# Reordering the written instruction lists of a two-layer decoder on one Trainium2 core

## The chip, the cores and the metric

The kernel runs on one core of a Trainium2 chip. The metric is the device time of one execution in microseconds (us), lower is better. Each time is that of a whole execution, the input loads and the output stores included.

## The reference, cut to what matters

The reference is a decoder of two layers with post-normalisation over 8 sequences of 256 tokens of 256 features. Each of six blocks adds its result to its input and normalises the sum.

```python
x = _layernorm(x + _L0_attn_ref(x, L0_attn_W_qkv, L0_attn_W_out))        # 16 heads of 64, rotary, windows of 128 keys and the window before
x = _layernorm(x + _L0_xattn_ref(x, ctx_1024, ctx_1024, ...))            # cross-attention, 16 heads of 64, all 256 keys
x = _layernorm(x + _L0_ffn_ref(x, L0_ffn_weight))                        # Hadamard transform, 4-bit activations, ternary weight
x = _layernorm(x + _L1_attn_ref(x, L1_attn_w_qkv, L1_attn_w_out))        # linear attention, 16 heads of 16, elu + 1, running sums
x = _layernorm(x + _L1_xattn_ref(x, ctx_1024, ctx_1024, pad_mask, subsq_mask, ...))  # cross-attention, 16 heads of 16, masks
x = _layernorm(x + _L1_ffn_ref(x, L1_ffn_w1, L1_ffn_w3, L1_ffn_w2))      # 8 experts, each takes 32 tokens of every sequence, width 704
```

## The kernel before, in words

**Stages.** The first five blocks are done one sequence n at a time, the experts at the end over all sequences (16 steps, each one expert on 128 tokens). A sequence passes through these stages, whose names are those of the lists: load.x and load.c (transposes of the input and of the context), qkv0.r0 to r7 and v0 to v3 (projections, the r ones with rotary), the eight head pairs of the first attention (a0 to a7), out0 and nx (output projection and normalised sum), tx (transpose of x), qkvx.0 to 11, the pairs x0 to x7 of the cross-attention, outx and nq, tq, quant (Hadamard product, then the quantiser), tf, ffn and n1, t1, qkv1.0, qkv1.1 and qkv1.v, elu and f1 (the features), tl.q and tl.k (their transposes), linkv, lin.0 and lin.1, lout and `to` (linear attention with its division), tp (transpose of the divided result), out1 and ny, ty, qkvy.q, k and v, the pairs y0 to y7, outy and nz, whose result goes to a scratch in DRAM. Of an expert step mx is the transpose of its tokens, mg.0 to mg.2 the gate and up products, md the down product and mz the normalisation. A head pair has up to five tokens: s (scores on TensorE, masked maximum on VectorE, exponentials on ScalarE), n (reciprocal of the row sum on VectorE, part of the scaling on GpSimd), m (the other part of the scaling, on VectorE), p (transposes of the probabilities on TensorE, copied out by ScalarE) and o (product with the values, copied out by VectorE).

**Order.** What each engine does when is written out by hand, as four texts of words: PE_ORDER (L54), ACT_ORDER (L124), DVE_ORDER (L158) and POOL_ORDER (L209), for TensorE, ScalarE, VectorE and GpSimd, with 1001, 641, 993 and 273 words. A word such as `2:s.x0@62` is the sequence, the stage, and, for TensorE, the PSUM bank of each group that the entry fills. The lists weave sequences together: the first layer of sequence n+1 (its front) runs between the entries of the second layer of sequence n. Each engine walks its own list in order and waits on semaphores. `entry_of` (L232) reads a word, `plan` (L283) counts the fills of each of the 8 banks in TensorE's order, and `ranks` (L299) gives each value that an engine hands on its place in that engine's list, so the semaphore values follow from the lists. `check_slots` (L329) and `check_moe` (L346) hold the conditions under which an order is allowed: among them, that the three slots of the ring of probabilities (p_ring) and the buffers of two pairs are free in time.

**Banks.** A TensorE entry first claims its banks: it waits until all that the last fill of each wanted bank held has been read, and until its operands have been read out of their banks.

```python
def claims(eng, n, wanted, operands=()):
    count = {}
    for places, past in ((wanted, 1), (operands, 2)):
        for stage, name in places:
            b = bank_of(n, stage, name)
            c = PLACE[(n, stage, name)][1] + past
            if b not in count or c > count[b][0]:
                count[b] = (c, stage, name, past)
    for b, (_, stage, name, past) in count.items():
        eng.wait_ge(drained[b], PLACE[(n, stage, name)][1] + past)
```

**Array shapes.** Most TensorE entries use the whole array (128*128 in the profile). s.x uses 64*128, s.a, s.y and lin 32*128, o.a, o.x and the narrow last tile of mg.2 128*64, o.y and lout 128*32, and the last tile of md 64*128.

**SP's queue.** SP issues the loads and stores in a fixed order (L663). For each sequence n it waits until x has been added into the scratch buffer (xby), loads x and the mask of sequence n+2, waits for nz of sequence n, issues its four stores, and then loads the context of sequence n+2 into the buffer that nz's sum occupied. load.c of sequence n+2 waits for that load.

**Lines.** On TensorE: L1267 all transposes of activations, L1273 the products, L1348, L1361 and L1371 the scores s.x, s.a and s.y, L1388 the transposes of p, L1403 o.y, L1409 o.a and o.x, L1293 the transpose of the ternary weight. On ScalarE: L917 to L921 the exponentials, L932 the copies of p, L941 the ELU, L958 the copy of mx. On VectorE: L1038 the normalisation of x, L1067 the division, L1118 the masked maximum, L1130 the reciprocal (n), L1136 the scaling (m), L1144 the copy of o, L1182 f1, L1198 the triangular mask of lin, L1225 the gated product. On GpSimd: L818 its part of the scaling.

Of the kernel before, what the change touches and what calls it, by code (L numbers as in the profile page):

```python
# [58 lines left out]
0:qkvx.5@4 0:qkvx.6@0 0:s.x0@51 0:qkvx.7@7 0:s.x1@36 0:qkvx.8@2 0:qkvx.9@4 0:s.x2@05 0:p.x0@71 0:qkvx.10@3 0:s.x3@62 0:p.x1@47 0:qkvx.11@1 0:s.x4@05
1:qkv0.v2@3 0:o.x0@4 0:p.x2@76 0:o.x1@1 0:s.x5@20 0:p.x3@45 0:o.x2@3 0:s.x6@76 0:p.x4@14 0:s.x7@53 0:o.x3@2 0:o.x4@0 1:qkv0.v3@1 0:p.x5@47 1:s.a2@2605  # L60
0:p.x6@31 0:o.x5@4 0:p.x7@72 0:o.x6@6 1:s.a4@3015 0:o.x7@4 1:p.a2@76 0:outx@2 1:p.a3@30 1:s.a6@4157 1:o.a2@6 1:p.a4@23 1:o.a3@0 1:p.a5@41 0:tq@6
1:s.a0@5723 0:quant@6 1:o.a4@0 1:p.a6@54 1:o.a5@1 1:p.a7@75 1:o.a6@4 0:tf@6 1:o.a7@7 0:ffn@5 1:p.a0@26 1:o.a0@3 0:t1@0 1:p.a1@52 0:qkv1.0@6 0:qkv1.1@1
0:qkv1.v@4 1:o.a1@7 1:out0@3 0:tl.q@0 0:tl.k@5 0:linkv@2 0:lin.0@6147 0:lin.1@3502 1:tx@6 1:qkvx.0@1 1:qkvx.1@4 0:lout@67 1:qkvx.2@3 0:to@50 1:qkvx.3@2
1:qkvx.4@1 0:tp@4 1:qkvx.5@6 0:out1@7 1:qkvx.6@3 1:s.x0@50 1:qkvx.7@2 1:s.x1@14 0:ty@6 1:qkvx.8@7 0:qkvy.q@3 0:qkvy.k@5 0:qkvy.v@2 1:qkvx.9@0 1:s.x2@61
1:p.x0@47 1:qkvx.10@3 1:s.x3@52 1:p.x1@04 1:qkvx.11@7 1:s.x4@61 2:load.x@3 1:o.x0@0 1:p.x2@45 1:o.x1@7 1:s.x5@23 1:p.x3@60 1:o.x2@1 1:s.x6@45 1:p.x4@76
1:s.x7@01 1:o.x3@2 1:o.x4@3 2:qkv0.r0@7 1:p.x5@64 0:s.y0@2530 2:qkv0.r1@1 1:p.x6@76 1:o.x5@4 1:p.x7@25 2:qkv0.r2@1 0:s.y2@3760 1:o.x6@4 0:p.y0@25
# [8 lines left out]
3:qkv0.r3@4 1:s.y4@0736 1:o.y0@5 1:p.y2@12 1:o.y1@4 2:outx@0 1:p.y3@71 1:s.y6@2365 1:o.y2@4 1:p.y4@07 1:o.y3@1 3:qkv0.r4@2 1:p.y5@30 1:o.y4@6 1:p.y6@75
2:tq@4 3:qkv0.r5@1 1:o.y5@2 1:p.y7@63 1:o.y6@0 2:quant@7 1:o.y7@5 3:qkv0.r6@4 3:s.a2@1260 3:qkv0.r7@3 1:outy@75 2:tf@4 3:qkv0.v0@1 3:qkv0.v1@2 2:ffn@6
3:s.a4@0745 3:qkv0.v2@1 3:qkv0.v3@2 2:t1@6 3:p.a2@10 3:load.c@2 2:qkv1.0@7 2:qkv1.1@6 2:qkv1.v@1 3:p.a3@03 3:s.a6@2457 3:o.a2@6 3:p.a4@10 3:o.a3@3
3:p.a5@24 2:tl.q@6 2:tl.k@5 3:s.a0@7310 2:linkv@6 3:o.a4@5 3:p.a6@27 3:o.a5@4 3:p.a7@36 2:lin.0@5127 3:o.a6@0 3:p.a0@36 3:o.a7@4 2:lin.1@5123 3:o.a0@6
3:p.a1@70 3:o.a1@5 2:lout@12 3:out0@7 2:to@03 2:tp@4 3:tx@6 2:out1@5 3:qkvx.0@1 3:qkvx.1@2 3:qkvx.2@7 3:qkvx.3@0 2:ty@3 3:qkvx.4@4 2:qkvy.q@6
2:qkvy.k@5 3:qkvx.5@1 2:qkvy.v@2 3:qkvx.6@7 3:s.x0@03 3:qkvx.7@4 3:s.x1@65 3:qkvx.8@1 3:qkvx.9@2 3:s.x2@70 3:p.x0@43 3:qkvx.10@6 3:s.x3@51 3:p.x1@24  # L80
3:qkvx.11@3 3:s.x4@70 4:load.x@6 3:o.x0@2 3:p.x2@45 3:o.x1@3 3:s.x5@16 3:p.x3@72 3:o.x2@0 3:s.x6@45 3:p.x4@37 3:s.x7@20 3:o.x3@1 3:o.x4@6 4:qkv0.r0@3
3:p.x5@74 2:s.y0@1562 4:qkv0.r1@0 3:p.x6@37 3:o.x5@4 3:p.x7@15 4:qkv0.r2@0 2:s.y2@6372 3:o.x6@4 2:p.y0@15 3:o.x7@0 2:p.y1@63 4:qkv0.r3@4 2:s.y4@7210
2:o.y0@5 2:p.y2@63 2:o.y1@4 3:outx@7 2:p.y3@26 2:s.y6@3105 2:o.y2@4 2:p.y4@72 2:o.y3@6 4:qkv0.r4@3 2:p.y5@17 2:o.y4@0 2:p.y6@25 3:tq@4 4:qkv0.r5@6
2:o.y5@3 2:p.y7@01 2:o.y6@7 3:quant@2 2:o.y7@5 4:qkv0.r6@4 4:s.a2@6307 4:qkv0.r7@1 2:outy@25 3:tf@4 4:qkv0.v0@6 4:qkv0.v1@3 3:ffn@0 4:s.a4@7245
4:qkv0.v2@6 4:qkv0.v3@3 3:t1@0 4:p.a2@67 4:load.c@3 3:qkv1.0@2 3:qkv1.1@0 3:qkv1.v@6 4:p.a3@71 4:s.a6@3452 4:o.a2@0 4:p.a4@67 4:o.a3@1 4:p.a5@34
3:tl.q@0 3:tl.k@5 4:s.a0@2167 3:linkv@0 4:o.a4@5 4:p.a6@32 4:o.a5@4 4:p.a7@10 3:lin.0@5632 4:o.a6@7 4:p.a0@10 4:o.a7@4 3:lin.1@5631 4:o.a0@0 4:p.a1@27
3:lout@56 4:o.a1@3 3:to@27 4:out0@1 3:tp@4 3:out1@0 4:tx@5 4:qkvx.0@6 3:ty@3 4:qkvx.1@2 3:qkvy.q@7 3:qkvy.k@1 4:qkvx.2@4 4:qkvx.3@0 4:qkvx.4@5
4:qkvx.5@6 3:qkvy.v@3 4:qkvx.6@2 4:s.x0@71 4:qkvx.7@4 4:s.x1@05 4:qkvx.8@6 4:qkvx.9@3 4:s.x2@27 4:p.x0@41 4:qkvx.10@0 4:s.x3@56 4:p.x1@34 4:qkvx.11@1
4:s.x4@27 5:load.x@0 4:o.x0@3 4:p.x2@45 4:o.x1@1 4:s.x5@60 4:p.x3@23 4:o.x2@7 4:s.x6@45 4:p.x4@12 4:s.x7@37 4:o.x3@6 4:o.x4@0 5:qkv0.r0@1 4:p.x5@24
3:s.y0@6503 5:qkv0.r1@7 4:p.x6@12 4:o.x5@4 4:p.x7@65 5:qkv0.r2@7 3:s.y2@0123 4:o.x6@4 3:p.y0@65 4:o.x7@7 3:p.y1@01 5:qkv0.r3@4 3:s.y4@2367 3:o.y0@5  # L90
# [1505 lines left out]
```

## Time and profile before

| What | Value |
|---|---|
| time, median of 3 runs | 1408.85 us (1405.96 to 1409.43) |
| the profiled execution | 1409.65 us |
| its span, first to last instruction | 1407.6 us |
| mean granted TensorE clock | 0.984 of full speed |
| TensorE busy | 1323.0 us, 94% of the span, 10024 matmuls |
| VectorE, ScalarE, GpSimd busy | 874.1, 681.8 and 392.3 us |
| DMA | 38 GB/s on average |

An engine's busy time counts what it executes. Idle time of TensorE is set down to the operation on another engine that released it. Matmuls are pipelined and their ends are modelled, so the row of a group reaches some 0.06 us into the next; the distance between the starts of two groups is what a group takes. The granted clock is 1.00 at 2.4 GHz and 0.50 at 1.2 GHz.

### The profile page before, as it was taken

The page shows a single profiled execution, that of the slowest core. Times are in us where ns is not written, and L with a number is a line of the kernel's source. Part 1 is how long each engine was busy: PE and PEld are TensorE (multiplying, and loading weights), DVE is VectorE, ACT ScalarE, POOL GpSimd, SP SyncE. Part 2 cuts the span into 40 slices and gives each one's busy share as a digit, 9 for nine tenths or more (in the row PEclk, how much of TensorE's full clock was granted, in tenths as well). Part 3 has the DMA queues.
Part 4 walks back from the last instruction along what each step waited for, and adds up shares of the span by engine and source line. Part 5 has one row for each costly group of instructions (what it writes and reads, how often), then busy time and mean ns, then how long its engine had stood idle before and what let it go on. Part 6 is the DMA issues. An engine that isn't in the chain of part 4 may idle for free.

```text
span 1407.6 us, 27354 instructions
## 1 busy us (share of the span) xinstructions
PE 1323.0 (94%) x10024; PEld 971.7 (69%) x10024; DVE 874.1 (62%) x2790; ACT 681.8 (48%) x2010; POOL 392.3 (28%) x548
## 2 busy tenths in 40 slices
...
DMA packets 38933, 53.32 MB, mean 38 GB/s; under 512 B 4561, under 2 KB 29457, under 8 KB 38801
## 3 DMA queue, kind: packets, MB, share of 16 engines
...
## 4 chain that ended last, share of the span: by engine, by line
PE 86%; DVE 7%; DMA 2%; issue 2%; ACT 2%; SPq 1%; POOL 0%; DVEq 0%; ACTq 0%; POOLq 0%
PE bank L1273 49%; PE bank L1388 11%; PE bank L1409 7%; PE bank L1348 5%; PE bank L1361 3%; PE bank L1371 2%; PE bank L1403 2%; PE bank L1267 2%; DMA r<-in_ctx 1%; PE bank L1490 1%; PE bank L1476 1%; DVE p_ring L1118 1%; SPq L663 1%; PE bank L1504 1%; DVE stats L1028 1%
## 5 line engine op out<-in xcount | busy, mean ns | idle before, releaser
L818 POOL TENSOR_SCALAR p_ring<-p_ring,rowinv 128x128 f32<-128x128 f32 (+1 forms) x256 | 202.7, 802 | 350.0 <-DVE rowinv L1130 349.8
L1273 PE MATMUL bank<-xT,w_area 128*128 128x256 f32 (+2 forms) x1536 | 291.7, 338 | 7.2 <-ACT xT L872 3.1
L1273 PEld LDWEIGHTS bank<-xT,w_area 128*128 128x128 f32 (+1 forms) x1536 | 232.3, 190 | 49.1 <-issue 27.5
L932 ACT ACTIVATE pt_area<-bank 128x512 f32<-128x512 f32 (+1 forms) x384 | 191.7, 557 | 136.7 <-PE bank L1388 136.1
L1388 PE MATMUL bank<-ident_s,p_ring 128*128 128x128 f32 x1408 | 193.7, 279 | 2.9 <-issue 2.0
L1388 PEld LDWEIGHTS bank<-ident_s,p_ring 128*128 128x128 f32 x1408 | 153.9, 141 | 47.8 <-issue 38.0
L1273 PE MATMUL bank<-w_area,o_area 128*128 128x256 f32 x704 | 162.0, 384 | 7.1 <-DVE o_area L1225 6.4
L1273 PEld LDWEIGHTS bank<-w_area,o_area 128*128 128x128 f32 x704 | 130.1, 190 | 32.3 <-issue 16.4
L917 ACT ACTIVATE p_ring<-p_ring,negmax 128x128 f32<-128x128 f32 (+1 forms) x256 | 112.8, 445 | 74.3 <-DVE negmax L1118 74.3
L1409 PE MATMUL bank<-pt_area,v_area 128*64 128x256 f32 (+1 forms) x1024 | 124.0, 366 | 3.2 <-ACT pt_area L932 3.1
L919 ACT ACTIVATE p_ring<-bank,negmax 128x256 f32<-128x256 f32 x256 | 117.9, 487 | 17.0 <-DVE negmax L1108 17.0
L921 ACT ACTIVATE p_ring<-p_ring,negmax 128x256 f32<-128x256 f32 x256 | 107.2, 501 | 29.9 <-DVE negmax L1118 29.9
L1108 DVE TENSOR_REDUCE negmax<-bank 128x2 f32<-128x512 f32 x128 | 82.4, 685 | 57.8 <-PE bank L1348 56.9
L872 ACT ACTIVATE v_area<-bank 128x512 f32<-128x512 f32 x72 | 43.2, 600 | 134.1 <-PE bank L1267 58.9
L1136 DVE TENSOR_SCALAR p_ring<-p_ring,rowinv 128x256 f32<-128x256 f32 x256 | 105.4, 453 | 4.0
L1118 DVE CUSTOM_DVE_ANT_0 p_ring<-bank,v_area 128x256 f32<-128x256 f32 x256 | 92.8, 419 | 15.0 <-PE bank L1371 10.5
L1409 PEld LDWEIGHTS bank<-pt_area,v_area 128*64 128x64 f32 x1024 | 63.5, 136 | 54.8 <-issue 35.4
L854 POOL TENSOR_SCALAR var_e<-mv 128x2 f32<-128x2 f32 x40 | 9.2, 230 | 321.2 <-DVE mv L1031 321.2
L809 POOL TENSOR_TENSOR qk_area<-o_area 128x256 f32<-128x256 f32 x64 | 46.8, 732 | 159.8 <-DVE o_area L1087 159.8
L1118 DVE CUSTOM_DVE_ANT_0 p_ring<-bank,mask 128x128 f32<-128x128 f32 (+1 forms) x256 | 75.3, 352 | 18.1 <-PE bank L1361 16.2
L1086 DVE TENSOR_TENSOR o_area<-bank,rope 128x512 f32<-128x512 f32 x64 | 44.0, 687 | 56.0 <-PE bank L1273 56.0
L1348 PE MATMUL bank<-qk_area 64*128 64x256 f32 x512 | 72.6, 402 | 0.0
...
## 6 DMA issues: line engine op xcount, KB each, us to landing
...
```

Source lines behind the costliest of these rows:

```text
L818: last = nc.gpsimd.tensor_scalar(p_ring[:, p, i, 0, 0:keys], p_ring[:, p, i, 0, 0:keys], rowinv[:, c, i, 0:1], None, ALU.mult)
L917: e = nc.scalar.activation(p[:, s, 0:keys], p[:, s, 0:keys], ACT.Exp, bias=bias, scale=-1.0, accum_out=total)
L919: e = nc.scalar.activation(p[:, s, :], bank[b][:, s * N:(s + 1) * N], ACT.Exp, bias=bias, accum_out=total)
L921: e = nc.scalar.activation(p[:, s, :], p[:, s, :], ACT.Exp, bias=bias, scale=-1.0)
L932: nc.scalar.activation(pt[:, slot, i, 0:cols], b[:, 0:cols], ACT.Copy).then_inc(done, 1)
L1108: nc.vector.tensor_reduce(least, two(b), AX.X, ALU.max, negate=True).then_inc(s_max, 1)
L1118: last = nc.vector.tensor_tensor_reduce(p[:, s, 0:keys], b[:, s * N:s * N + keys], mask, scale, BIG, ALU.add, ALU.min, least[:, s:s + 1])
L1136: last = nc.vector.tensor_scalar(p_ring[:, p, i, 1, :], p_ring[:, p, i, 1, :], rowinv[:, c, i, 1:2], None, ALU.mult)
L1273: last = mm(out, lhsT, rhs, start=(i == 0), stop=(i == len(pairs) - 1))
L1348: last = mm(b[:, qb * N:(qb + 1) * N], qkT[h][head, k, 0, tok(qb)], qkT[h][head, k, 1, :], start=True, stop=True)
L1388: last = tr(b[:, tok(col)], p_ring[:, slot, i, s, tok(kb)], ident[:, :])
L1409: last = mm(b[64 * s:64 * s + 64, q0:N], V[h][:, kb, (2 * k + s) * DH:(2 * k + s + 1) * DH], pt[:, slot, s, kb * N:kb * N + N - q0], start ...
```

## The change

Only the four texts change. Each holds the same entries as before in another order: 465 of TensorE's 1001 entries stand at another position, 290 of ScalarE's 641, 553 of VectorE's 993 and 83 of GpSimd's 273. The bank digits differ in 795 of TensorE's entries. Code, instructions, tiles, buffers and DMAs stay, and so does the order of SP's queue. The parts of the diff that the prediction speaks of, TensorE's list first (the ternary weight in the front of sequence 0, the front of sequence 2 with load.c, lin and the cross-attention, the turned entries in the front of sequence 5, and mx.4 and mx.5 of the experts), then VectorE's (the ternary weight; nz and f1 in the front of sequence 3):

```diff
 PE_ORDER = """
...
-0:p.a6@73 0:tern@12 0:s.a0@2105 0:o.a5@7 0:p.a7@34 0:o.a6@6 1:qkv0.r0@2 1:qkv0.r1@1 0:p.a0@05 0:o.a7@7 1:qkv0.r2@6 0:p.a1@32 0:o.a0@4 1:qkv0.r3@0
...
+1:load.c@6 1:load.x@3 0:tern@73 0:s.a0@2015 0:o.a6@3 0:p.a7@74 1:qkv0.r0@2 1:qkv0.r1@6 0:p.a0@50 0:o.a7@1 1:qkv0.r2@7 0:p.a1@03 1:qkv0.r3@5 0:o.a0@4
...
-2:qkv0.v1@7 1:ffn@1 2:s.a4@6045 2:qkv0.v2@3 2:qkv0.v3@7 1:t1@1 2:p.a2@36 2:load.c@7 1:qkv1.0@0 1:qkv1.1@1 1:qkv1.v@3 2:p.a3@62 2:s.a6@7450 2:o.a2@1
-2:p.a4@36 2:o.a3@2 2:p.a5@74 1:tl.q@1 1:tl.k@5 2:s.a0@0236 1:linkv@1 2:o.a4@5 2:p.a6@70 2:o.a5@4 2:p.a7@21 1:lin.0@5370 2:o.a6@6 2:p.a0@21 2:o.a7@4
-1:lin.1@5372 2:o.a0@1 2:p.a1@06 1:lout@53 2:o.a1@7 1:to@06 2:out0@2 1:tp@4 1:out1@1 2:tx@5 2:qkvx.0@3 1:ty@7 2:qkvx.1@0 1:qkvy.q@6 1:qkvy.k@2
-2:qkvx.2@4 2:qkvx.3@1 2:qkvx.4@5 2:qkvx.5@3 1:qkvy.v@7 2:qkvx.6@0 2:s.x0@62 2:qkvx.7@4 2:s.x1@15 2:qkvx.8@3 2:qkvx.9@7 2:s.x2@06 2:p.x0@42 2:qkvx.10@1
...
+2:qkv0.v1@6 1:ffn@1 2:qkv0.v2@3 2:qkv0.v3@7 2:s.a4@3105 1:t1@7 2:p.a2@36 1:qkv1.0@1 1:qkv1.1@6 2:load.c@2 2:p.a3@53 1:qkv1.v@1 2:s.a6@2746 2:o.a2@1
+2:o.a3@5 2:p.a4@70 1:tl.q@1 1:tl.k@5 2:p.a5@47 2:s.a0@2036 1:linkv@1 2:o.a4@5 2:p.a6@07 2:o.a5@4 2:p.a7@12 1:lin.0@5370 2:o.a6@1 2:p.a0@26 1:lin.1@7245
+2:o.a7@3 2:p.a1@16 2:o.a0@7 1:lout@21 2:o.a1@4 1:to@07 2:out0@5 1:tp@2 1:out1@0 2:tx@4 2:qkvx.0@2 2:qkvx.1@1 1:ty@5 2:qkvx.2@0 1:qkvy.q@5 1:qkvy.k@7
+1:qkvy.v@3 2:qkvx.3@4 2:qkvx.4@6 2:qkvx.5@1 2:s.x0@07 2:s.x1@54 2:qkvx.6@1 2:qkvx.7@6 2:qkvx.8@3 2:qkvx.9@1 2:p.x0@43 2:s.x2@06 2:s.x3@52 2:qkvx.10@7
...
-5:s.a0@3602 4:linkv@7 5:o.a4@5 5:p.a6@13 5:o.a5@4 5:p.a7@67 4:lin.0@5013 5:o.a6@2 5:p.a0@67 5:o.a7@4 4:lin.1@5016 5:o.a0@7 5:p.a1@32 5:o.a1@5 4:lout@01
-5:out0@3 4:to@26 4:tp@4 5:tx@7 4:out1@5 5:qkvx.0@0 5:qkvx.1@1 5:qkvx.2@3 5:qkvx.3@2 4:ty@6 5:qkvx.4@4 4:qkvy.q@7 4:qkvy.k@5 5:qkvx.5@0 4:qkvy.v@1
...
+5:o.a4@5 5:p.a6@13 5:o.a5@4 5:p.a7@67 4:lin.0@1530 5:o.a6@7 5:p.a0@46 5:o.a7@2 4:lin.1@4653 5:p.a1@70 5:o.a0@2 5:o.a1@6 5:out0@4 4:lout@76 4:to@02
+5:tx@3 5:qkvx.0@4 4:tp@0 5:qkvx.1@3 4:out1@6 5:qkvx.2@7 5:qkvx.3@2 5:qkvx.4@5 4:ty@1 5:qkvx.5@7 4:qkvy.q@3 4:qkvy.k@4 4:qkvy.v@1 5:qkvx.6@7 5:s.x0@24
...
-md.2@4 7:to@63 mg.0.3@5 mg.1.3@2 7:tp@0 mg.2.3@1 7:out1@7 mx.4@4 mx.5@6 md.3@3 mg.0.4@5 mg.1.4@0 7:ty@2 mg.2.4@1 7:qkvy.q@4 7:qkvy.k@7 7:qkvy.v@6
...
+md.2@7 7:to@13 mg.0.3@4 mg.1.3@5 7:tp@6 mg.2.3@4 mx.4@5 7:out1@1 mg.0.4@0 mx.5@3 mg.1.4@5 md.3@6 7:ty@1 mg.2.4@5 7:qkvy.q@2 7:qkvy.k@0 md.4@7
...
 DVE_ORDER = """
...
-0:s.a6 0:n.a5 0:m.a5 0:s.a7 0:o.a2 0:n.a6 0:m.a6 0:o.a3 0:o.a4 0:n.a7 0:m.a7 0:tern 0:s.a0 0:s.a1 0:o.a5 0:o.a6 0:n.a0 0:m.a0 1:qkv0.r0 0:n.a1 0:m.a1
...
+0:n.a5 0:m.a5 0:s.a6 0:o.a2 0:s.a7 0:n.a6 0:o.a3 0:m.a6 0:o.a4 0:tern 0:n.a7 0:o.a5 0:m.a7 0:s.a0 0:s.a1 0:n.a0 0:m.a0 1:qkv0.r0 1:qkv0.r1 0:n.a1
...
-1:s.y6 1:s.y7 1:o.y2 1:o.y3 2:nq 3:qkv0.r4 1:o.y4 3:qkv0.r5 1:o.y5 1:o.y6 2:quant 1:o.y7 3:qkv0.r6 3:s.a2 3:s.a3 1:outy 2:ffn 1:nz 3:n.a2 3:s.a4 2:n1
-3:m.a2 3:n.a3 3:m.a3 3:qkv0.r7 3:s.a5 3:n.a4 3:m.a4 2:qkv1.0 2:qkv1.1 3:n.a5 3:m.a5 3:s.a6 3:o.a2 3:s.a7 2:f1 3:o.a3 3:n.a6 3:m.a6 2:tl.q 3:n.a7 3:s.a0
...
+2:outx 1:s.y6 1:s.y7 1:o.y2 1:o.y3 1:o.y4 2:nq 3:qkv0.r4 3:qkv0.r5 1:o.y5 1:o.y6 2:quant 3:qkv0.r6 1:o.y7 3:s.a2 3:s.a3 1:outy 2:ffn 3:s.a4 3:n.a2
+3:n.a3 2:n1 3:m.a2 1:nz 3:qkv0.r7 3:s.a5 3:m.a3 3:n.a4 2:qkv1.0 2:qkv1.1 3:n.a5 3:m.a4 3:m.a5 3:s.a6 2:f1 3:o.a2 3:o.a3 3:s.a7 3:n.a6 2:tl.q 3:m.a6
...
```

## Rows read from the trace of the kernel before

**Rows 1.** The page: busy time by engine, and the ended-last chain by engine.
```profile
PE 1323.0 (94%) x10024; PEld 971.7 (69%) x10024; DVE 874.1 (62%) x2790; ACT 681.8 (48%) x2010; POOL 392.3 (28%) x548
...
PE 86%; DVE 7%; DMA 2%; issue 2%; ACT 2%; SPq 1%; POOL 0%; DVEq 0%; ACTq 0%; POOLq 0%
```

**Rows 2.** Timeline of TensorE, 95 to 100 us: start, us, line, groups.
```profile
95.46 1.03 PE L1273 MATMUL bank<-xT,w_area 128*128 128x256 f32 x4
96.32 1.03 PE L1273 MATMUL bank<-cT,w_area 128*128 128x256 f32 x4
97.28 1.13 PE L1348 MATMUL bank<-qk_area 64*128 64x256 f32 x8
98.34 1.13 PE L1273 MATMUL bank<-xT,w_area 128*128 128x256 f32 x4
99.31 1.03 PE L1273 MATMUL bank<-cT,w_area 128*128 128x256 f32 x4
```

**Rows 3.** Timeline of TensorE, 240 to 255 us: o.x groups.
```profile
240.00 1.95 PE L1409 MATMUL bank<-pt_area,v_area 128*64 128x256 f32 x16
...
253.38 1.08 PE L1409 MATMUL bank<-pt_area,v_area 128*64 128x256 f32 x8
```

**Rows 4.** Waits of TensorE by line and releaser: total us, times, longest.
```profile
PE bank L1267 <- DVE x L1038: 11.4, 10, 2.6
PE bank L1267 <- DVE v_area L1067: 8.4, 3, 2.8
PE bank L1267 <- DMA r<-in_ctx: 8.1, 6, 1.7
PE bank L1267 <- DVE v_area L1182: 6.5, 6, 1.1
PE bank L1273 <- DVE o_area L1225: 6.4, 4, 1.7
PE bank L1293 <- issue: 5.5, 1, 5.5
...
PE bank L1409 <- ACT pt_area L932: 3.1, 4, 0.9
...
PE bank L1273 <- ACT xT L958: 2.8, 6, 0.6
```

**Rows 5.** Windows: stretch, us, busy PE, PEld, DVE, ACT, POOL (xcount), PEclk, DMA.
```profile
540.00:550.00 10.00, 10.00 (x76) 6.67 (x73) 8.15 (x19) 8.50 (x31) 4.65 (x6) 1.00 0.01 2
```

**Rows 6.** Timeline of TensorE, 450 to 458 us: wide products, then load.c's wait.
```profile
451.17 3.70 PE L1273 MATMUL bank<-w_area,xT 128*128 128x512 f32 x8
...
457.82 0.66 PE L1267 MATMUL bank<-ident_s,r 128*128 128x128 f32 x4 [1.30 <-DMA r<-in_ctx]
```

**Rows 7.** Timeline of VectorE, 453 to 469 us: after nz, and f1.
```profile
453.08 0.17 DVE L1130 RECIPROCAL rowinv<-rowsum 128x4 f32<-128x4 f32 x1
...
454.96 0.62 DVE L1136 TENSOR_SCALAR p_ring<-p_ring,rowinv 128x256 f32<-128x256 f32 x2
...
468.76 1.29 DVE L1182 SCALAR_TENSOR_TENSOR v_area<-v_area 128x512 f32<-128x512 f32 x2
```

**Rows 8.** Timeline of ScalarE, 466 to 468 us: the last ELU instruction.
```profile
466.77 0.63 ACT L941 ACTIVATE v_area<-v_area 128x512 f32<-128x512 f32 x1
```

**Rows 9.** Windows: a stretch in which the granted clock (PEclk) is 0.50.
```profile
805.77:809.18 3.41, 3.41 (x10) 2.69 (x11) 0.00 (x0) 1.18 (x2) 1.31 (x2) 0.50 0.00 0
```

**Rows 10.** Timeline of TensorE, 806 to 810 us: out0's product in that stretch.
```profile
806.50 3.29 PE L1273 MATMUL bank<-wout,v_area 128*128 128x256 f32 x8
```

**Rows 11.** Timeline of TensorE, 482 to 483 us: p.a1.
```profile
482.28 0.87 PE L1388 MATMUL bank<-ident_s,p_ring 128*128 128x128 f32 x6
```

**Rows 12.** Timeline of GpSimd, 480 to 483 us: the scaling that p.a1 waits for.
```profile
480.86 1.28 POOL L818 TENSOR_SCALAR p_ring<-p_ring,rowinv 128x128 f32<-128x128 f32 x2 [2.47 <-DVE rowinv L1130]
```

**Rows 13.** Windows: from the quantiser to the second lin of one layer.
```profile
591.20:636.40 45.20, 41.79 (x364) 27.60 (x364) 41.50 (x149) 27.81 (x93) 14.92 (x24) 1.00 0.05 13
```

**Rows 14.** Lines of ScalarE: the exponentials of s.x: xcount, busy us, mean ns.
```profile
L919 ACT ACTIVATE p_ring<-bank,negmax 128x256 f32<-128x256 f32 x256 | 117.9, 487 | 17.0 <-DVE negmax L1108 17.0
```

More of the change, by code:

```diff
@@ L59 @@
[L59 to L66, printed above, removed]
@@ L75 @@
[L75 to L82, printed above, removed]
@@ L83 @@
[L83 to L90, printed above, removed]
@@ L99 @@
-4:p.y3@17 4:s.y6@6025 4:o.y2@4 4:p.y4@31 4:o.y3@7 6:qkv0.r4@6 4:p.y5@03 4:o.y4@2 4:p.y6@15 5:tq@4 6:qkv0.r5@7 4:o.y5@6 4:p.y7@20 4:o.y6@3 5:quant@1
-4:o.y7@5 6:qkv0.r6@4 6:s.a2@7623 6:qkv0.r7@0 4:outy@15 5:tf@4 6:qkv0.v0@7 6:qkv0.v1@6 5:ffn@2 6:s.a4@3145 6:qkv0.v2@7 6:qkv0.v3@6 5:t1@2 6:p.a2@73
-6:load.c@6 5:qkv1.0@1 5:qkv1.1@2 5:qkv1.v@7 6:p.a3@30 6:s.a6@6451 6:o.a2@2 6:p.a4@73 6:o.a3@0 6:p.a5@64 5:tl.q@2 5:tl.k@5 6:s.a0@1073 5:linkv@2
-6:o.a4@5 6:p.a6@61 6:o.a5@4 6:p.a7@02 5:lin.0@5761 6:o.a6@3 6:p.a0@02 6:o.a7@4 5:lin.1@5760 6:o.a0@2 6:p.a1@13 5:lout@57 6:o.a1@6 5:to@13 6:out0@0
@@ new lines @@
+0:s.x4@43 0:o.x0@5 0:o.x1@1 0:p.x2@76 0:s.x5@25 0:p.x3@30 0:o.x2@7 0:p.x4@14 0:s.x6@27 0:s.x7@63 0:o.x3@1 0:o.x4@0 1:qkv0.v3@5 0:p.x5@71 1:s.a2@6230
+0:p.x6@71 0:o.x5@4 0:o.x6@2 0:p.x7@37 1:s.a4@1054 0:o.x7@2 1:p.a2@76 0:outx@3 1:p.a3@61 1:s.a6@5047 1:o.a2@6 1:p.a4@52 1:o.a3@0 0:tq@6 1:p.a5@14
+1:s.a0@5732 0:quant@6 1:o.a4@0 1:p.a6@71 0:tf@7 1:o.a5@1 0:ffn@5 1:o.a6@7 1:p.a7@65 1:p.a0@32 1:o.a7@6 1:o.a0@4 0:t1@1 1:p.a1@72 0:qkv1.0@0 0:qkv1.1@7
+1:o.a1@5 0:qkv1.v@1 1:out0@6 0:tl.q@0 0:tl.k@6 0:linkv@2 0:lin.0@6174 0:lin.1@3250 1:tx@6 1:qkvx.0@7 1:qkvx.1@2 0:lout@60 1:qkvx.2@6 0:to@73 1:qkvx.3@4
@@ new lines @@
+3:qkv0.r5@1 1:o.y5@4 1:o.y6@5 2:quant@7 1:p.y7@12 3:qkv0.r6@6 1:o.y7@4 3:s.a2@7250 3:qkv0.r7@3 2:tf@6 1:outy@72 3:qkv0.v0@1 3:qkv0.v1@4 2:ffn@7
+3:s.a4@6104 3:qkv0.v2@7 3:qkv0.v3@5 2:t1@2 3:p.a2@61 2:qkv1.0@7 2:qkv1.1@6 3:load.c@1 2:qkv1.v@3 3:p.a3@12 3:s.a6@6547 3:o.a2@0 3:p.a4@31 3:o.a3@2
+2:tl.q@6 2:tl.k@5 3:p.a5@42 3:s.a0@7310 2:linkv@6 3:o.a4@5 3:p.a6@27 3:o.a5@4 3:p.a7@36 2:lin.0@2517 3:o.a6@0 3:p.a0@26 2:lin.1@1253 3:o.a7@7 3:p.a1@06
+3:o.a0@4 3:o.a1@1 2:lout@25 3:out0@3 2:to@40 2:tp@1 3:tx@2 2:out1@6 3:qkvx.0@1 3:qkvx.1@5 3:qkvx.2@7 3:qkvx.3@0 3:qkvx.4@6 2:ty@5 3:qkvx.5@2 2:qkvy.q@4
```

268 lines of the change are left out of this document (144 added, 124 removed).

## The prediction

> **What bounds the kernel now.** I read the page first, then TensorE's timeline, its waits, and the other engines only where one of them releases TensorE. The page shows TensorE busy for 1323.0 of 1407.6 us, and the chain that ended last lies on it for 86% [rows 1]. So a microsecond counts only if TensorE spends it: on work, on the price of going from one group of matmuls to the next, or on waiting. The work is fixed, since the lists hold the same entries before and after: 1001 for TensorE, 641 for ScalarE, 993 for VectorE, 273 for GpSimd. Two things are left. The first is the price between groups. In [rows 2] a half group of four 128x256 matmuls on the full array (128*128) starts 0.86 us before the next one; if the next group has another array shape (64*128) it is 0.96, and the first half group after that one takes 0.97. One change of shape thus costs 0.10 at the end of the old shape and 0.10 at the start of the new one. [Rows 3] say the same for another shape: two groups of 128*64 side by side take 1.95, one alone 1.08, so two alone would be 2.16; less the 0.06 by which a modelled end overlaps the next start, the neighbour saves 0.15. The second is the waits of [rows 4], of which the reader is to see that eight kinds hold 52.2 us, and that in most the last releaser is VectorE.
>
> **The change, part by part.** No instruction and no DMA is added or taken away; entries move (465 positions in TensorE's list, 290, 553 and 83 in the others), and 795 of 1001 bank texts differ. Each entry moves with all its instructions.
>
> *Shape.* Giving each entry its array shape from the code and counting neighbours that differ, I get 643 changes before and 516 after: 127 fewer. The price of one lies between 0.093 (the end of the old shape alone) and 0.20 [rows 2]; I take 0.15, what the neighbour in [rows 3] saves, since the change makes just such pairs. 127 x 0.15 = **-19.1** (-11.8 to -25.4). Some 60 of the 127 lie in the cross-attention of layer 0 (s.x, p.x, o.x, qkvx). In such a stretch TensorE is busy for all of 10.00 us while ScalarE is for 8.50 and VectorE for 8.15 [rows 5]: they have a seventh to spare, which a TensorE that is 0.15 per group of about 1 faster uses up. By this row the 60 still count; that is the weakest cover in my sum. The Trainium skill, in TensorEngine Tiling (Array Packing), section PSUM Bottleneck, says that tiling speeds up TensorE but not the evacuation of PSUM, which may become the bottleneck; by that the 60 would save nothing, and the sum would be smaller by 9.0.
>
> *Waits that shorten.* load.c waits for the context, 8.1 us in six waits, the one in [rows 6] 1.30. Its entry goes behind two groups of 128x512; eight such matmuls take 3.70, which is two groups, so it asks 3.7 later. But SP issues the context load behind the stores that wait for nz, and on VectorE nz goes, from front 3 on, behind s.a4, two reciprocals, n1 and m.a2: 453.08 to 455.58 and 0.2 more for the second reciprocal [rows 7], 2.7 later. That leaves 1.0 of gain in five fronts and all in one: 8.1 to 2.8, **-5.3**. Behind nz on SP wait the four stores and the context load only. tl.q waits for f1, 6.5 in six. f1 starts at 468.76 [rows 7], though its input, ScalarE's ELU, is done at 467.40 [rows 8]; it now passes o.a2 and s.a7, and can start 1.36 earlier where 1.1 was waited: to 1.0, **-5.5**. s.a7 is then late by f1's 1.29, which p.a7, several groups later, covers; without that cover it costs up to 1.29 six times. tp waits 2.8 three times [rows 4] for the divided result; in fronts 5 and 7 the lists are turned (out0 ahead of lout, nx ahead of the division, qkvx.0 ahead of tp), so one stays: **-5.6**. The ten waits of tx and t1 for the normalised x are 11.4 [rows 4]; three of 2.6 ahead of tx stay, and of the other 3.6 those of t1 go, since ffn moves up and n1 ahead of nz: **-3.0**. md waits 1.7 four times for the gated product; more entries stand before it: to 1.7, **-4.7**. The transposed ternary weight, one wait of 5.5, comes ahead of n.a7 and m.a7 on VectorE and behind one more group on TensorE, 0.9 each: **-1.9**. mg.0 waits 2.8 for the copy of mx, which now stands two entries ahead: **-2.3**. o.a waits 3.1 for the copies of p; p.a1 moves ahead of one o.a: **-2.6**. *Clock.* After long waits the granted clock is seen at 0.50, that is at 1.2 instead of 2.4 GHz: [rows 9] are one such stretch of 3.41 us, and [rows 10] eight matmuls in it, 3.29 instead of 1.73 by [rows 2]. There are twelve stretches, most of this length; TensorE stood 2.8 for tp before this one. With their waits I expect three to go, 1.5 each: **-4.5**. Together -35.4.
>
> *Waits that are new.* In fronts 5 and 7 out0, to and qkvx.0 stand nearer to what they need: 0.7, 0.85 and 0.95 by the distances in TensorE's order, twice: **+5.0**. p.a1 starts at 482.28, its operand is ready on GpSimd at 482.14 [rows 11, 12]: 0.14 of slack. An o.a group of 0.8 goes from before it to behind it, so it waits 0.66, four times: **+2.6**. The banks have no row of their own. Between two uses of a bank TensorE has less other work than before (p.x at least 2.0 us of it before, 0.8 after; lin 1.0 and 0.1). The nearest rows are the waits for ScalarE's copies, 3.1 in four, and 2.8 in six [rows 4]; I bound this by 0 and by 9.0, ten waits of 0.9, and take the middle, **+4.5**, as distances under one copy occur some ten times. A gain is excluded, as a bank asked for sooner is not free sooner. For pairs of s.x side by side, whose maxima and exponentials come in one block, the trace has no row; between 0 and 9.0 (all that its 60 changes save) I take **+4.5**. Together +16.6.
>
> *At nothing:* moved entries of ScalarE, VectorE and GpSimd whose result is asked for later than it is ready; what hides them is TensorE's queue. From the quantiser to the second lin VectorE is busy 41.50 of 45.20 us, TensorE 41.79 [rows 13]; both at once leave no more than 3.4 per layer to gain, and as little cover: an entry misplaced by one there costs its own 0.7 or so.
>
> **Sum:** -19.1 - 35.4 + 16.6 = -37.9. The profiled execution took 1409.65 (2.05 around its span of 1407.6), 0.8 above the median of 1408.85: 1409.65 - 37.9 - 0.8 = **1371**.
>
> **The rivals.** *R1, evacuation takes it back:* the maxima, exponentials and copies of p bound the cross-attention, the 60 changes save nothing (+9.0) and the new waits go to their upper ends (+9.0): -37.9 + 18 = -20, 1389; 1382 to 1404. For it: 85% of ScalarE, and nearer bank uses. Against it: TensorE stands nowhere in that stretch now [rows 5]. This is also what the skill's section above would make of it.
>
> *R2, slower:* pairs of s.x side by side. One pair brings ScalarE four exponentials of 0.49 [rows 14], 2.0 us. If the second pair's block runs ahead of the copies of p that TensorE needs for o.x, TensorE waits 2.0 at each of the 22 places where s.x lost a change of shape: 44 us, more than the 37.9: 1415. It decides from 37.9 / 22 = 1.7 per place. Against it: ScalarE's list is reordered too, and the pair after can be filled with qkvx.
>
> *R3, nothing comes of it:* the edit does not do what it says, or gains and waits cancel: 1409. The count 643 to 516 is in the text itself, so only the cancelling is left.
>
> **How the numbers follow.** A measurement of this kernel can tell about 0.3% (4.2 us) from no change. Chances: the forecast 0.62 (1350 to 1385), R1 0.25, R3 0.04, R2 0.09. Forecast and R1 are faster: 0.87; same 0.04; slower 0.09. Below, the shape at 0.20 and no new bank or pair waits give -25.4 - 35.4 + 7.6 = -53, 1356, and one more microsecond from each of six layers in the stretch of [rows 13] gives 1350. Above, the range takes in most of R1: 1400.
>
> **What would show it.** Right: TensorE's busy time falls by about 19 and its idle time by about 15; the rows for v_area L1182, for in_ctx and for v_area L1067 shrink to about 1.0, 2.8 and 2.8; two s.x groups side by side take 0.15 less than two alone; 9 stretches at 0.50. R1: waits at L1388, L1409 or L1348 on ScalarE or VectorE of 15 us or more, and ScalarE above 95% busy in cross-attention. R2: waits of 1.7 and more at o.x or p.x behind s.x pairs, over 40 us together. The forecast is wrong if TensorE's busy time stays at 1323, or if waits at releasers that are not in [rows 4] come to more than 20 us.

## The result, and the profile after

The changed kernel takes 1347.09 us (median of 4 runs, 1343.24 to 1351.43) against 1407.62 (1405.96 to 1409.43) before. The ratio is 0.9565, with a 95% interval of 0.9533 to 0.9597: 61 us faster, where 38 were forecast and 1350 was the lower end of the range. The first run was profiled: 1347.39 us, span 1344.4.

The page after, the lines that answer to [rows 1], with the span:

```profile
span 1344.4 us, 27347 instructions
...
PE 1289.6 (96%) x10024; PEld 970.6 (72%) x10024; DVE 859.5 (64%) x2790; ACT 682.4 (51%) x2010; POOL 394.3 (29%) x548
...
PE 85%; DVE 8%; issue 2%; DMA 2%; ACT 1%; SPq 1%; POOL 1%; DVEq 0%; POOLq 0%
```

TensorE's busy time fell by 33.4 us (forecast: 19, which left out my own clock term of 4.5), its idle time, span less busy, from 84.6 to 54.8, by 29.8 (forecast: 15). The mean granted clock rose from 0.984 to 0.993. The waits after, in the columns of [rows 4]:

```profile
PE bank L1267 <- DMA r<-in_ctx: 4.8, 4, 3.2
PE bank L1273 <- ACT xT L872: 4.7, 6, 0.8
PE bank L1267 <- DVE x L1038: 4.1, 5, 1.1
...
PE bank L1267 <- DVE v_area L1067: 2.8, 1, 2.8
...
PE bank L1273 <- DVE o_area L1225: 1.7, 1, 1.7
PE bank L1267 <- DVE v_area L1182: 1.7, 3, 0.9
...
PE bank L1409 <- ACT pt_area L932: 1.3, 1, 1.3
...
PE bank L1409 <- DVE qk_area L1198: 0.9, 1, 0.9
...
PE bank L1476 <- DVE o_area L1198: 0.7, 2, 0.3
PE bank L1293 <- issue: 0.6, 1, 0.6
```

All eight kinds of [rows 4] shrank: together from 52.2 to some 17. The copies of mx (L958) are not in the list any more. The row for the normalised x (L1038), from which I expected only 3.0 us to go, lost 7.3. One of my signs of being wrong was no sign at all: waits on releasers outside these eight kinds come to 29.1 now, over its bound of 20, but they came to 25.4 before.

**A ledger for all runs.** I give each TensorE entry the distance from its neighbour's last start that this pair of kinds takes undisturbed, from the trace before; the sum over a list is its undisturbed time. What an entry is later than that by over 0.25 us is a wait; what is lost in and beside stretches of half clock is the clock's; the rest is left over. The last start of TensorE is the sum. These waits are 0.1 to 0.2 us longer each than the view's, since the ends of matmuls are modelled. The split depends somewhat on which distances count as undisturbed: taken from four traces (both kernels, runs 7 and 10) instead of one, it gives about -18, -34 and -12 for shapes, waits and clock.

| | before | after | change | forecast |
|---|---|---|---|---|
| undisturbed (shapes) | 1282.4 | 1263.3 | -19.1 | -19.1 |
| waits | 83.3 | 49.5 | -33.8 | -14.3 |
| lost to half clock | 17.7 | 6.8 | -10.9 | -4.5 |
| left over, and the first group | 17.6 | 17.4 | -0.2 | 0 |
| last start | 1401.0 | 1337.0 | -64.0 | -37.9 |

So the shapes came out as forecast (to the tenth by chance, given that spread), and the miss of 26 is 19.5 in the waits and 6.4 in the clock.

### The profile page after: what moved, and what is told of

Same layout as the page of the kernel before. It is cut to its first block, busy times and chain, and to the rows that moved or that the text cites. A ratio compares the mean times of both kernels' runs of the same rounds, so it can differ in the third digit from the quotient of the medians.

```text
span 1344.4 us, 27347 instructions
## 1 busy us (share of the span) xinstructions
PE 1289.6 (96%) x10024; PEld 970.6 (72%) x10024; DVE 859.5 (64%) x2790; ACT 682.4 (51%) x2010; POOL 394.3 (29%) x548
## 4 chain that ended last, share of the span: by engine, by line
PE 85%; DVE 8%; issue 2%; DMA 2%; ACT 1%; SPq 1%; POOL 1%; DVEq 0%; POOLq 0%
PE bank L1273 49%; PE bank L1388 11%; PE bank L1409 6%; PE bank L1348 5%; PE bank L1361 3%; PE bank L1371 3%; PE bank L1403 2%; PE bank L1267 2%; DVE p_ring L1118 1%; PE bank L1490 1%; PE bank L1504 1%; DMA r<-in_ctx 1%; SPq L663 1%; PE bank L1476 1%; DVE o_area L1198 1%
## 5 line engine op out<-in xcount | busy, mean ns | idle before, releaser
L1273 PE MATMUL bank<-xT,w_area 128*128 128x256 f32 (+2 forms) x1536 | 286.1, 334 | 5.8 <-ACT xT L872 4.7
L1388 PE MATMUL bank<-ident_s,p_ring 128*128 128x128 f32 x1408 | 188.5, 277 | 3.6 <-issue 1.2
L1409 PE MATMUL bank<-pt_area,v_area 128*64 128x256 f32 (+1 forms) x1024 | 119.3, 363 | 2.5 <-ACT pt_area L932 1.3
L1409 PEld LDWEIGHTS bank<-pt_area,v_area 128*64 128x64 f32 x1024 | 65.0, 136 | 54.8 <-issue 28.7
L1136 DVE TENSOR_SCALAR p_ring<-p_ring,rowinv 128x256 f32<-128x256 f32 x256 | 96.6, 422 | 2.1
L1273 PE MATMUL bank<-cT,w_area 128*128 128x256 f32 x256 | 67.5, 387 | 0.0
L1348 PE MATMUL bank<-qk_area 64*128 64x256 f32 x512 | 66.6, 393 | 0.0
```

The source lines that it names most:

```text
L1136: last = nc.vector.tensor_scalar(p_ring[:, p, i, 1, :], p_ring[:, p, i, 1, :], rowinv[:, c, i, 1:2], None, ALU.mult)
L1273: last = mm(out, lhsT, rhs, start=(i == 0), stop=(i == len(pairs) - 1))
L1348: last = mm(b[:, qb * N:(qb + 1) * N], qkT[h][head, k, 0, tok(qb)], qkT[h][head, k, 1, :], start=True, stop=True)
L1388: last = tr(b[:, tok(col)], p_ring[:, slot, i, s, tok(kb)], ident[:, :])
L1409: last = mm(b[64 * s:64 * s + 64, q0:N], V[h][:, kb, (2 * k + s) * DH:(2 * k + s + 1) * DH], pt[:, slot, s, kb * N:kb * N + N - q0], start ...
```

## The experiments

Banks given out anew mean that each fill takes the bank that has been empty longest by a reckoned schedule. The lists of my kernels are printed on more lines, so a line number in their rows is 46 higher than in those of before (L1084 is L1038). Ratios are to the kernel before, timed on the same chip.

**1. nx ahead of out1, alone, in the kernel before** (fronts 2, 4 and 6; VectorE's list of front 4):

```diff
-4:out0 3:out1 4:nx 3:ny
+4:out0 4:nx 3:out1 3:ny
```

> The kernel before with one edit, three times: on VectorE nx of fronts 2, 4 and 6 goes ahead of out1 of the sequence before. Theory: nx was held only by its place behind out1 in VectorE's list, so the three waits of tx of 2.6 shrink to about the 1.0 that the changed kernel shows, 1.6 each, -4.9 in all; if the three half-clock stretches that follow these waits in the kernel before go with them, 1.5 each comes on top, -9.4. Rival: nx is late for another reason (GpSimd's reciprocal root, or out0's own product), and nothing changes: 0.

Measured: 1401.12, ratio 0.9930 (0.9908 to 0.9952), -9.4. VectorE before, around nx of front 2, shows why:

```profile
343.19 0.25 DVE L1031 BATCH_NORM_AGGREGATE mv<-stats 128x2 f32<-128x6 f32 x2
344.75 0.69 DVE L1154 TENSOR_TENSOR r<-bank,x 128x512 f32<-128x512 f32 x1 [1.31 <-PE bank L1273]
345.48 0.75 DVE L1028 BATCH_NORM_STATS2 stats<-r 128x6 f32<-128x256 f32 x2
346.38 0.25 DVE L1031 BATCH_NORM_AGGREGATE mv<-stats 128x2 f32<-128x6 f32 x2
346.54 0.71 DVE L1038 TENSOR_SCALAR x<-r,mv,rstd 128x256 f32<-128x256 f32 x2
```

out0's statistics end at 343.4; VectorE then stands 1.31 us for out1's product, works through out1 and reaches nx only at 346.54. In the run it reaches it after GpSimd's root:

```profile
344.17 0.73 DVE L1084 TENSOR_SCALAR x<-r,mv,rstd 128x256 f32<-128x256 f32 x2 [1.36 <-POOL rstd L901]
```

tx waits 3.1 in all instead of 8.2; ty, which now stands behind a later ny, waits 2.1; half clock costs 13.4 instead of 17.7. The three stretches of half clock behind tx are gone, while the one near 499 has grown from 3.41 to 6.83. The theory holds for tx and for the clock behind it. That the medians differ by just the 9.4 forecast is partly luck: the two traces differ by 7.4, as ty takes back some of the wait. This one place, which I had read as staying, is worth 7 to 9.

**2. The same place undone in the changed kernel.**

```diff
-4:out0 4:nx 3:out1 3:ny
+4:out0 3:out1 4:nx 3:ny
```

> The changed kernel with the same place undone: nx of fronts 2, 4 and 6 behind out1 again on VectorE, and GpSimd's tx entry behind its out1 entry as before. Theory: tx waits 2.6 again in three fronts, +4.9, and half-clock stretches come back behind them, up to +4.5: +5 to +9. Rival: in the changed kernel other work covers it, 0 to +2.

Measured: 1353.62, ratio 0.9594 (0.9566 to 0.9623), which is 0.0029 or 4.1 us over the changed kernel's ratio; the intervals overlap, the ledger does not leave it open: tx 3.3 to 8.2, waits +4.1, half clock in all unchanged (6.6). The wait holds. Of the clock's part one stretch came back: the changed kernel still has half clock behind tx in fronts 2 and 4, and here front 6 has it too (at 928.9). But a stretch that the changed kernel has at 1265.0, in the experts, is missing in this trace, so the sum stays.

**3. The cross-attention alone.** TensorE's list of front 2, without banks:

```diff
-s.x0 qkvx.7 s.x1 qkvx.8 qkvx.9 s.x2 p.x0 qkvx.10 s.x3
+s.x0 s.x1 qkvx.6 qkvx.7 qkvx.8 qkvx.9 p.x0 s.x2 s.x3 qkvx.10
```

> The kernel before with the stretches of cross-attention (from qkvx.1 to outx, all eight fronts, all four engines) in the changed kernel's order and the rest as before; banks are given out anew, the longest free one first. 77 changes of array shape fewer than before (611 to 534 between entries). Theory: 0.15 each, -11.6, and no new wait at s.x, p.x or o.x. Rival R1 of the prediction: evacuation takes it back, 0 to -3. Second rival: a change of shape costs 0.33, which would explain the whole of what I forecast too little (42 over 127), -25.

**4. Banks alone** (an excerpt of front 2):

```diff
-2:p.a0@21 2:o.a7@4 1:lin.1@5372 2:o.a0@1 2:p.a1@06 1:lout@53
+2:p.a0@05 2:o.a7@2 1:lin.1@6174 2:o.a0@0 2:p.a1@53 1:lout@61
```

> The kernel before in its own order, all bank numbers given out anew, the longest free one first. Theory: which bank an entry takes decides nothing as long as it is free in time, 0 within 0.3%. Rival: the other banks are a part of the gain of their own; the kernel before has few waits that can be a bank's, so at most -5; and if the new numbers are worse than the written ones, up to +5.

Measured: run 3 takes 1403.97, ratio 0.9948 (0.9929 to 0.9967); run 4 takes 1413.90, ratio 1.0023 (1.0010 to 1.0037). Run 4 has new banks in the order before, and they cost 3.3 us: lin.1 waits 2.5 in six layers for its banks. Run 3's banks are given out by the same rule, so it is to be compared with run 4: -9.9. Its undisturbed time fell by the whole 11.6; against it stand one wait of 3.7 at p.x1 of front 0 and 1.2 of clock. The pair in its trace:

```profile
521.90 2.00 PE L1394 MATMUL bank<-qk_area 64*128 64x256 f32 x16
523.83 1.13 PE L1319 MATMUL bank<-xT,w_area 128*128 128x256 f32 x4
```

Two s.x groups side by side take 1.93 from start to start, where one alone takes 1.06 [rows 2], so 0.19 is saved. What follows: a change of shape costs about 0.15, not 0.33; R1 does not hold; and the one other set of banks that was tried cost 3.3 us.

**5. TensorE's and ScalarE's lists alone.** Against the changed kernel, VectorE's list of front 3 among others:

```diff
-3:s.a4 3:n.a2 3:n.a3 2:n1 3:m.a2 1:nz
+1:nz 3:n.a2 3:s.a4 2:n1 3:m.a2 3:n.a3
```

> TensorE's and ScalarE's lists of the changed kernel, VectorE's and GpSimd's of the kernel before; banks given out anew, the longest free one first. Theory: TensorE's order saves its 19 by shape in any case, and the waits for VectorE are set by VectorE's own list, so those of f1 (6.5), of the normalised x (11.4), of the gated product (6.4) and of the ternary weight (5.5) come back, about 19 more than the changed kernel has (1.7, 4.1, 1.7 and 0.6 plus 1.5): 1347 + 19 to 1347 + 30, the upper end if half-clock stretches come back as well. Rival: TensorE's order alone does it, at most +5.

Measured: 1409.04, ratio 1.0000 (0.9985 to 1.0014). The whole gain is gone, more than either theory had. The undisturbed time is the changed kernel's, 1263.3, but the waits are 97.4 and the clock takes 23.3:

```profile
PE bank L1313 <- DVE x L1084: 20.9, 13, 2.6
PE bank L1313 <- DVE v_area L1228: 11.5, 6, 2.7
...
PE bank L1339 <- issue: 8.1, 1, 8.1
```

The normalised x (L1084) now has 20.9 where the kernel before has 11.4, f1 (L1228) 11.5 where it has 6.5: a TensorE that asks sooner waits longer for a VectorE that goes by its old list. The new banks are a small part of it (lin.1 waits 3.0).

**6. Three fronts turned, in the kernel before.** TensorE's list of front 5, without banks:

```diff
-lout out0 to tp tx out1 qkvx.0 qkvx.1
+out0 lout to tx qkvx.0 tp qkvx.1 out1
```

> The kernel before with fronts 3, 5 and 7 turned as fronts 5 and 7 are in the changed kernel (out0 ahead of lout, tx and qkvx.0 ahead of tp, nx ahead of the division on VectorE, tp's copy behind qkvx.0's on ScalarE), same banks, the rest as before. Three waits of 2.8 for tp go, and three times 0.7, 0.9 and 0.9 come at out0, to and qkvx.0, of which the kernel before has none in these fronts: waits change by about -0.9 in all. Theory: a long wait is followed by a stretch at half clock and three short ones are not, so the stretches behind tp near 499, 806 and 1113 go, 1.5 each: -4.5, together -5. Rival: the stretches come by time or by total idle time, the clock stays as it is, 0 to -1.

Measured: 1404.62, ratio 0.9962 (0.9944 to 0.9979), -5.1. The wait of tp (8.9 in three) is gone; out0, to and qkvx.0 have 7.5 more, ty 2.3: waits in all are 2.0 longer. The clock's loss falls from 17.7 to 11.4, and the three stretches behind tp are gone. The turn pays by the clock alone, and the forecast that its waits nearly cancel (-5.6 + 5.0 for two fronts) was right but for ty. In this trace the sum of the clock is less clean than it looks: two stretches that the edit does not touch (near 348 and 1321) are gone as well, one near 303 is new, and one near 958 has doubled.

**7. Projections that need only the context as fillers,** on top of the change (even fronts; odd ones likewise):

```diff
-out0 tp out1 tx qkvx.0 qkvx.1 ty qkvx.2 qkvy.q qkvy.k qkvy.v
+out0 tp qkvy.v out1 tx qkvy.k qkvx.0 qkvx.1 ty qkvx.2 qkvy.q
```

> The changed kernel with front 3 turned like 5 and 7, and the projections qkvy.v and qkvy.k, which need only the context, moved into TensorE's waits of fronts 2 to 7: qkvy.v between tp and out1 (even) or between lout and to (odd), qkvy.k between tx and qkvx.0, with their copies moved on ScalarE and VectorE; banks anew. Each takes 1.7 and covers a wait of 0.9 or 1.1. Theory: the six waits of qkvx.0 (5.6 with one in front 1, which stays), two of out1 behind tp (1.9), two of `to` (1.8), tp (3.0) and most of tx (3.3) go: -12 to -14 of wait, less about 2 of new ones at front 3's out0: 1334 to 1338. Rival: the waits move on to ty, qkvy.q and lout, and it stays within 0.3% of 1347.

Measured: 1325.34, ratio 0.9407 (0.9388 to 0.9426): 22 us below the changed kernel, more than expected: the theory had left the clock out, and the waits fell further too. Waits 49.5 to 33.6, half clock 6.8 to 1.7; qkvx.0 waits once (0.9), out1, `to` and tp nowhere. The page and the first waits:

```profile
PE 1282.1 (97%) x10024; PEld 967.4 (73%) x10024; DVE 859.6 (65%) x2790; ACT 681.5 (51%) x2010; POOL 394.6 (30%) x548
```

```profile
PE bank L1313 <- DMA x<-in_x: 4.1, 1, 4.1
PE bank L1313 <- DMA r<-in_ctx: 2.9, 3, 1.1
PE bank L1522 <- DVE o_area L1244: 2.9, 5, 1.3
```

This is the fastest version timed here; run 12 is no different from it.

**8. The changed kernel with the old cross-attention** (the diff of run 3 the other way round).

> The changed kernel with the stretches of cross-attention (from qkvx.1 to outx, all fronts and engines) in the order of the kernel before; banks anew. 77 more changes of array shape (484 to 561). Theory: 0.15 each, +11.6, and waits as in the changed kernel: about 1359. Rival R1 of the prediction: the stretch is bound by evacuation either way, +3 or less.

Measured: 1365.25, ratio 0.9685 (0.9657 to 0.9714), 0.0120 or 17 us over the changed kernel. Undisturbed +11.6 as expected; waits +5.8 (among them lin.1 +2.1 by my banks, mx.8 +1.5, and 3.2 at p.x0, p.x6 and p.x7 of fronts 0 and 7) and clock +3.7. In the changed order s.x, p.x and o.x have no wait over 0.25 us at all. The profiled execution is the slowest of four, so its parts come to more than the 17. R1 falls here too.

**9. Four of VectorE's moves alone, in the kernel before.** VectorE's list of front 3, two of them:

```diff
-2:ffn 1:nz 3:n.a2 3:s.a4 2:n1 3:m.a2
+2:ffn 3:n.a2 3:s.a4 2:n1 1:nz 3:m.a2
...
-3:s.a6 3:o.a2 3:s.a7 2:f1
+3:s.a6 2:f1 3:o.a2 3:s.a7
```

> The kernel before with four of VectorE's moves alone, TensorE's list and the banks as they were: nx ahead of out1 in fronts 2, 4 and 6, f1 right behind s.a6 in all six layers, nz behind s.a4 and n1 in all fronts, the ternary weight ahead of n.a7 and m.a7. Theory: the waits for f1 (6.5), t1 (six of 0.2 to 0.4) and tx (about 5) shrink, but load.c, which TensorE asks for at the old place, waits longer by what nz is late, up to 1.7 to 2.5 in six fronts (+10 to +15), and copies behind f1 are late by its 1.29: all in all -4 to +4, since one list without the other only moves the waits. Rival: VectorE's list alone brings the gain, -12 or more.

Measured: 1427.23, ratio 1.0098 (1.0069 to 1.0127): slower by 1%, some 14 us, beyond the theory's range. tl.q's waits are gone but for 0.3 and tx has 3.1, and yet (L1434 is p.a2, which waits for the scaling m):

```profile
PE bank L1313 <- DMA r<-in_ctx: 19.3, 6, 3.4
...
PE bank L1434 <- DVE p_ring L1182: 3.4, 6, 0.6
```

load.c waits 19.3 where it had 8.1, as expected; waits in all are 7.1 longer. What the theory lacked is the clock: 28.6 instead of 17.7 is lost to it. Neither TensorE's and ScalarE's lists (run 5) nor these four moves together (run 9) gain anything alone; one of the four by itself, nx, does (run 1).

**10. Many further small moves** on top of run 7, in all four lists. TensorE's of front 4, two of them, without banks:

```diff
-o.a2 p.a4 o.a3 tl.q tl.k p.a5 s.a0 linkv o.a4 p.a6 o.a5 lin.0
+o.a2 o.a3 p.a4 tl.q tl.k p.a5 s.a0 o.a4 p.a6 linkv o.a5 lin.0
```

> The kernel of the run that filled the waits with qkvy.v and qkvy.k, with many further small moves in all four lists that bring groups of one shape together and entries ahead of their waits; 31 changes of shape fewer (485 to 454), banks anew. Theory: 31 times 0.15 is -4.7, and of the waits of 33.6 that the filled kernel has left a quarter to a half goes: 1325 - 5 - 8 to -16, 1304 to 1312. Rival: the shorter waits are gone already and pairs of one shape now wait for evacuation: 1320 to 1330.

Measured: 1331.02, ratio 0.9428 (0.9414 to 0.9443), no gain on run 7, a miss. The undisturbed time fell by 5.6, but waits rose from 33.6 to 43.5: tl.q from 2.7 to 5.8, lin.0 from 1.8 to 4.0, mx from 1.4 to 3.2. My reading is that pairs of one shape, bought by asking earlier for what VectorE hands on, cost more than they save; the run moves too much at once to show which move did it.

**11. f1 behind s.a7 again, in the changed kernel.**

```diff
-3:s.a6 2:f1 3:o.a2 3:o.a3 3:s.a7
+3:s.a6 3:o.a2 3:o.a3 3:s.a7 2:f1
```

> The changed kernel with one of VectorE's moves undone: f1 behind s.a7 (and the o.a copies before it) in the six layers, everything else as changed. f1 starts later by s.a7's maxima (1.1) and by up to two copies of 0.4, so tl.q waits 1.1 to 1.9 longer six times. Theory of the prediction, that the term is worth about -5.5: +5 to +11 on 1347. Rival: in this stretch VectorE is busy throughout, so what f1 loses s.a7 gains and a later wait (p.a7, lin, lout) gives it back: 0 to +4.

Measured: 1362.61, ratio 0.9669 (0.9648 to 0.9690), 0.0104 or 14.7 us over the changed kernel:

```profile
PE bank L1313 <- DVE v_area L1228: 13.5, 6, 2.8
```

tl.q has 11.1 more, as expected, nothing gives it back, and the clock takes 3.9 more, which takes the time beyond the theory's +11. The rival falls: even where VectorE is busy nearly throughout, its order decides what TensorE waits for. In the kernel before the whole wait for f1 is 6.5 [rows 4], so the move can save no more than that there; here TensorE asks sooner, and it saves 11.1. So the worth of one move depends on the other lists, and the terms of my sum do not simply add.

**12. Run 7 with only the cross-attention of run 10.** Front 5, an excerpt:

```diff
-5:p.x6 5:o.x5 5:p.x7 6:qkv0.r1 6:qkv0.r2 4:s.y2
+5:o.x5 5:p.x6 6:qkv0.r1 6:qkv0.r2 5:p.x7 4:s.y2
```

> The filled kernel with only the cross-attention stretches of the combined one: 15 changes of shape fewer (485 to 470), the stretch from the quantiser to lout as in the filled kernel. Theory: VectorE and ScalarE have slack in cross-attention and none from the quantiser to lin, so the small moves pay here and cost there: -2.3 against the filled kernel's 1325, no new wait. Rival: the moves cost waits in both stretches: +2 or more.

Measured: 1326.46, ratio 0.9411 (0.9392 to 0.9430), the same as run 7. Undisturbed -2.9; load.c +1.6, s.y4 +1.0 and mx +0.8 take it back. The largest of them, load.c, stands outside the stretch that was moved, so neither theory is borne out cleanly.

## Why the prediction was wrong in size

The direction and most mechanisms were right; three terms of the sum were mis-sized, all to the same side. Of the miss of 26, 5.1 is the wait of tx, which I said would stay; 6.3 is waits that I put at nothing (lout, lin.0, p.x6 and p.x7); 6.6 is new waits that did not come; 6.4 is the clock; the rest is the ternary weight (3.0) and mg (1.8), less what load.c, tl.q and o.a fell short. The range missed too, because its lower end varied the shapes, the new waits and one microsecond a layer, and held tx, the waits left out and the clock fixed.

**Shapes, -19.1: right.** Taken as 0.15 from [rows 3], measured as -19.1 with 0.2 left over, -11.6 of 77 changes in run 3 and +11.6 in run 8. The stretches of cross-attention hold 77 of the 127 changes, not some 60, so more of the sum hung on them than I said. The weakest cover that I named, the evacuation in cross-attention, held: the changed kernel there,

```profile
514.00:524.00 10.00, 10.00 (x82) 6.80 (x82) 8.00 (x19) 8.24 (x28) 6.24 (x7) 1.00 0.00 1
```

has TensorE busy throughout and ScalarE at 82% (85% in [rows 5]), in ten microseconds of the same kind of stretch. By the rule of the Trainium skill's TensorEngine Tiling (Array Packing), PSUM Bottleneck, evacuation may become the bottleneck once tiling has sped TensorE up fourfold; in these runs, which change the order and not the tiling, it has not.

**Waits that shorten, -30.9 without the clock: too small.** By the ledger, term by term:

| Term | forecast | measured |
|---|---|---|
| load.c | -5.3 | -3.7 |
| tl.q for f1 | -5.5 | -4.5 |
| tp | -5.6 | -6.0 |
| tx and t1 | -3.0 | -8.1 |
| md | -4.7 | -5.0 |
| ternary weight | -1.9 | -4.9 |
| mg after mx | -2.3 | -4.1 |
| o.a | -2.6 | -1.2 |
| not counted: lout, lin.0, p.x6 and p.x7 | 0 | -6.3 |

The step that failed is the sentence "three of 2.6 ahead of tx stay". I compared TensorE's lists, where the entries around tx stand as before in fronts 2, 4 and 6, and missed in VectorE's list that nx had passed out1. They did not stay but fell to some 1.0; tx of front 4, before and after:

```profile
653.96 0.66 PE L1267 MATMUL bank<-ident_s,x 128*128 128x128 f32 x4 [2.59 <-DVE x L1038]
...
628.05 0.66 PE L1267 MATMUL bank<-ident_s,x 128*128 128x128 f32 x4 [0.95 <-DVE x L1038]
```

Runs 1 and 2 show the place from both sides: nx moved alone takes 5.1 off tx's wait, and moved back it adds 4.9. The second step is an omission: the waits of lout and lin.0 were as large as some of the eight kinds that [rows 4] picks, and I left them out of the sum, which cost another 4.3. Before, then after (L1490 is lout, L1476 lin):

```profile
PE bank L1490 <- DVE qk_area L1198: 3.4, 3, 1.1
PE bank L1476 <- DVE qk_area L1187: 2.8, 2, 1.7
...
PE bank L1476 <- DVE qk_area L1187: 1.2, 2, 1.0
PE bank L1490 <- DVE qk_area L1198: 0.4, 2, 0.2
```

No run separates which move shortened these two, nor why the ternary weight and mg gained more than forecast; that stays open. For load.c the forecast left 2.8, spread over five fronts, and one wait of 3.2, in front 4, is left. For o.a, o.a1's waits went (2.4) and one of 1.5 came at o.a4 in front 0, behind the ternary weight.

**Waits that are new, +16.6: too large.** Where I had a row or a distance the forecast held: out0, to and qkvx.0 +5.0, measured +4.4; p.a1 +2.6, measured +2.4. The two terms without a row, taken at the middle of their bounds, did not. The pairs of s.x, +4.5, brought no wait (run 8). For the banks, also +4.5, the ledger's remaining terms together are +3.2, and the rows that can only be a bank's (L1476 and L1409 behind L1198) are 1.6 of it. A middle was the wrong choice for the pairs: [rows 5] were the nearest rows and showed slack.

**Clock, -4.5: too small.** 10.9 came. I let three stretches of some twelve go; the clock's own rows have 11 before and 5 after. Two of the three behind tp went (fronts 5 and 7, which were turned), one of the three behind tx (front 6; fronts 2 and 4 kept theirs), and, which I had not counted, the 10.24 us at the ternary weight, and those behind t1 of sequence 0 and tf of sequence 7, whose waits fell from 2.4 to 1.1 and from 2.5 to 0.7. Half clock fills 47.7 us of the trace before and 21.2 of the one after, as many as 7.8 stretches of 3.41 fewer, 1.4 each; so the price of one (1.5) was right and their number wrong. The eight matmuls by which I priced it [rows 10] are out1's product, not out0's; the price is the same.

**Rivals.** R1 is refuted by runs 3 and 8. R2 needed 1.7 us at each pair; there is none. R3 is out. The way to lose the gain was another one, and runs 5 and 9 show it: lists moved on one engine without the other's (run 5: nothing gained; run 9: 1% lost).
